# Two bit-linear FFN loops around attention: layer-norm sums on ScalarE, maxima over eight tiles, down-projection staggered by token tile

### What does this kernel compute?

```python
def act_quant(x):
    scale = 127.0 / jnp.clip(jnp.max(jnp.abs(x), axis=-1, keepdims=True), 1e-05)
    return jnp.clip(jnp.round(x * scale), -128, 127) / scale
def ffn(x):                       # w1: 4096x1024, w2: 1024x4096, ternary
    h = bit_linear(x, w1)         # act_quant(x) @ weight_quant(w1).T
    h = depthwise_conv1d(h)       # 3 taps along the tokens, with bias
    h = jax.nn.silu(h)
    return bit_linear(h, w2)      # act_quant over all 4096 of h
x = x + 0.5 * ffn(_layernorm(x))
x = x + attn(_layernorm(x))       # 16 heads of 64, relative position bias
x = x + 0.5 * ffn(_layernorm(x))
```

### What was edited?

- The layer norm's sum and sum of squares are taken by ScalarE with an accumulating output; GpSimd turns them into mean and inverse deviation. VectorE's bn_stats and bn_aggr leave the loop.
- VectorE no longer takes a maximum in each step, and ScalarE no longer writes absolute values for it. A reduction over eight (or four) stored hidden tiles at once, with absolute value, runs at steps 20, 23, 27, 30 and 34 of a group, followed by a merge with the running maximum. A run that wraps round the ring of 36 slots is split in two.
- The down-projection is done pair by pair for each token tile: the output tiles of a group start and end four steps apart, each over 16 steps, and are evicted one at a time.
- The first FFN no longer adds its input. ScalarE evicts its scaled output to `z1s`; the projection phase loads `x` and `z1s` for each of 32 tiles, adds them on VectorE, and stores the sums of the first 17 tiles to `x1s`.
- The second FFN still adds its input on VectorE.

```diff
+        self.z1s = nc.dram_tensor("z1s", [R1, D], F32).ap()
+        self.x1s = nc.dram_tensor("x1s", [R2 + 127, D], F32).ap()
...
-            self.ffn(ph, 8, R1, self.x0d, self.x1s, True)
+            self.ffn(ph, 8, R1, self.x0d, self.z1s, True)
...
+        def out_step(m):
+
+            return 32 + A + 16 + 4 * m
+
+        def out_at(n):
+            m, r = divmod(n - out_step(0), 4)
+            return m if r == 0 and 0 <= m < 8 * NG else None
+
+        def chunk(n):
+
+            out = []
+            for m in range(8 * NG):
+                p = n - (out_step(m) - 16)
+                if 0 <= p < 16:
+                    out.append((m, p))
+            return sorted(out, key=lambda mp: -mp[1])
+
+
+        MAXR = {20: (0, 8), 23: (8, 16), 27: (16, 24), 30: (24, 28), 34: (28, 32)}
+
+        def max_runs(g, c0, c1):
+
+            a = (32 * g + c0) % YR
+            k = min(c1 - c0, YR - a)
+            return [r for r in ((a, k), (0, c1 - c0 - k)) if r[1]]
+
+
+        mx_end = list(itertools.accumulate(
+            sum(len(max_runs(g, *r)) for r in MAXR.values()) for g in range(NG)))
+        LASTN = out_step(8 * NG - 1) + 1
...
-                    if o == 10 and 0 <= tg < NG:
-                        if startup and tg == 0:
-                            sync.wait_ge(ternd.h, ternd.at(2 * NC))
-                        for k in range(4):
-                            load_res(tg, 0, k)
-                    if o == A + 17 and 0 <= tg < NG:
-                        store_res(tg, 0)
-                        for k in range(4):
-                            load_res(tg, 1, k)
-                    if o == A + 1 and 0 <= tg - 1 < NG:
-                        store_res(tg - 1, 1)
+                    m = out_at(n)
+                    if m is not None:
+                        store_res(m)
+                    if not startup:
+                        m = out_at(n + 14)
+                        if m is not None:
+                            load_res(m)
...
-                    if s == 0:
-                        vector.wait_ge(xild.h, xild.at(16 * (i + 1)))
-                        vwait()
-                        for j in range(2):
-                            vector.bn_stats(sm["bn6"][:r, 6 * j:6 * j + 6],
-                                            xin[:r, 512 * j:512 * (j + 1)]
-                                            ).then_inc(vs.h, vs.up())
-                    elif s == 1:
-                        vwait()
-                        if i:
-                            vector.wait_ge(xcd.h, xcd.at(i))
-                            vector.wait_ge(rsd.h, rsd.at(i))
-                        vector.bn_aggr(sm["mv"][:r], sm["bn6"][:r, :12]
-                                       ).then_inc(bnd.h, bnd.up())
-                    elif s == 3:
+                    if s == 3:
...
+                def largest(g, c0, c1):
+
+                    if c0 == 0 and g:
+                        vector.wait_ge(mtd.h, mtd.at(g))
+                    vector.wait_ge(yd.h, yd.at(32 * g + c1))
+                    for a, k in max_runs(g, c0, c1):
+                        ys = big[:, o_y + 512 * a:o_y + 512 * (a + k)].rearrange(
+                            "p (c t) -> p t c", t=512)
+                        if c0 == 0 and a == (32 * g) % YR:
+                            vector.reduce_max(M, ys, axis=AX.X, apply_absolute_value=True
+                                              ).then_inc(mxd.h, mxd.up())
+                        else:
+                            vector.wait_ge(mxd.h, mxd.n)
+                            vector.reduce_max(Mk, ys, axis=AX.X,
+                                              apply_absolute_value=True
+                                              ).then_inc(mkd.h, mkd.up())
+                            vector.wait_ge(mkd.h, mkd.n)
+                            vector.tensor_tensor(M, M, Mk, AL.max
+                                                 ).then_inc(mxd.h, mxd.up())
...
-                    for xg, h, at in ((tg, 0, A + 16), (tg - 1, 1, A)):
-                        if o == at and 0 <= xg < NG:
-                            vector.wait_ge(mm2d.h, mm2d.at(32 * xg + 16 * (h + 1)))
-                            for k in range(4):
-                                m = 8 * xg + 4 * h + k
-                                vector.wait_ge(xrl[k].h, xrl[k].at(16 * (m // 4 + 1)))
-                                c = 4 * (xg % 2) + k
-                                vector.scalar_tensor_tensor(
-                                    xres[k], psA[:, 512 * k:512 * (k + 1)],
-                                    sm["e2"][:, c:c + 1], xres[k], AL.mult, AL.add
-                                ).then_inc(xod.h, xod.up())
+                    m = out_at(n)
+                    if m is not None and not startup:
+                        k, c = m % 4, 4 * ((m // 8) % 2) + m % 4
+                        vector.wait_ge(mm2d.h, mm2d.at(m + 1))
+                        vector.wait_ge(xrl[k].h, xrl[k].at(16 * (m // 4 + 1)))
+                        vector.scalar_tensor_tensor(
+                            xres[k], psA[:, 512 * k:512 * (k + 1)], sm["e2"][:, c:c + 1],
...
-                    if 0 <= n - 3 < NS:
-                        m = n - 3
-                        vector.wait_ge(yad.h, yad.at(m + 1))
-                        if m % 32 == 0:
-                            if m:
-                                vector.wait_ge(mtd.h, mtd.at(m // 32))
-                            if startup and m == 0:
+                    for dn, run in MAXR.items():
+                        mg, r = divmod(n - dn, 32)
+                        if r == 0 and 0 <= mg < NG:
+                            if startup and mg == 0 and run[0] == 0:
                                 vector.wait_ge(ternd.h, ternd.at(NC + 4))
-                            vector.tensor_copy(M, cv[m % 3][:, :]).then_inc(mxd.h, mxd.up())
-                        else:
-                            vector.wait_ge(mxd.h, mxd.n)
-                            vector.tensor_tensor(M, M, cv[m % 3][:, :], AL.max
-                                                 ).then_inc(mxd.h, mxd.up())
+                            largest(mg, *run)
                     if 4 <= o < 20 and 0 <= tg < NG:
...
+                def mm2_pair(m, p):
+
+                    g, h, k = m // 8, (m // 4) % 2, m % 4
+                    ps = psA[:, 512 * k:512 * (k + 1)]
+                    if h == 0:
+                        tensor.wait_ge(rqd.h, rqd.at(16 * g + p + 1))
+                    if p == 0:
+                        if m >= 4:
+                            tensor.wait_ge(xod.h, xod.at(m - 3))
+                        tensor.matmul(ps, self.neg[0:2, 0:1].broadcast_to([2, 128]),
+                                      cs16[0:2, 512 * h:512 * (h + 1)],
+                                      start=True, stop=False)
+                    for c in (2 * p, 2 * p + 1):
+                        ins = tensor.matmul(
+                            ps, yq[:, 512 * c + 128 * k:512 * c + 128 * (k + 1)],
+                            T2[:, 1024 * c + 512 * h:1024 * c + 512 * (h + 1)],
+                            start=False, stop=(c == NC - 1))
+                    if p == 15:
+                        ins.then_inc(mm2d.h, mm2d.up())
+                    elif h == 1 and k == 3:
+                        ins.then_inc(yqf.h, yqf.up())
 
...
-                    if s == 2:
-                        scalar.wait_ge(bnd.h, bnd.at(i + 1))
+                    if s == 0:
+                        scalar.wait_ge(xild.h, xild.at(16 * (i + 1)))
                         scalar.activation(xin[:r, :], xin[:r, :], AF.Identity,
-                                          bias=sm["mv"][:r, 0:1], scale=-1.0
+                                          accum_out=sm["ssum"][:r, 0:1]
+                                          ).then_inc(smd.h, smd.up())
+                    elif s == 1:
+                        scalar.wait_ge(mnd.h, mnd.at(i + 1))
+                        scalar.activation(xin[:r, :], xin[:r, :], AF.Identity,
+                                          bias=sm["mean"][:r, 0:1], scale=-1.0
                                           ).then_inc(xcd.h, xcd.up())
+                    elif s == 2:
+                        scalar.wait_ge(xcd.h, xcd.at(i + 1))
+                        if i:
+                            scalar.wait_ge(ltd.h, ltd.at(i))
+                        scalar.activation(q16[:r, :].bitcast(BF16), xin[:r, :], AF.Square,
+                                          accum_out=sm["ssq"][:r, 0:1]
+                                          ).then_inc(sqd.h, sqd.up())
                     elif s == 5:
                         scalar.wait_ge(fcd.h, fcd.at(i + 1))
...
-                    if 0 <= n - 3 < NS:
-                        m = n - 3
-                        scalar.wait_ge(yd.h, yd.at(m + 1))
-                        scalar.activation(cv[m % 3][:, :], yslot(m), AF.Abs
-                                          ).then_inc(yad.h, yad.up())
```

(144 more changed lines are left out.)

16 lines of the change are left out of this document (6 added, 10 removed).

### What did one profiled run look like?

The page is one execution under the profiler, slowest core; times in us unless marked ns, Lnnn a source line. Parts: engine busy times, 40 slices in busy tenths (PEclk is TensorE's granted clock), DMA queues, the critical chain, the costliest instruction groups (busy, mean ns, idle before and its releaser), DMA issues. The chain is left out here.

```text
span 3528.0 us, 53039 instructions; the slowest of 8 cores (3506.5 to 3528.0 us)
## 1 busy us (share of the span) xinstructions
PE 2864.4 (81%) x14312; PEld 1178.1 (33%) x14456; DVE 2195.6 (62%) x3335; ACT 2291.8 (65%) x2698; POOL 613.8 (17%) x827
## 2 busy tenths in 40 slices
PE   0266999999988973877779999999999973699998
PEld 0043444444433431333322222222222232434443
DVE  4778998999987933222224444444444434999894
ACT  1788766776774611222259999999999913776672
POOL 0012443443442200000000000000000000344320
PEclk9989999999998986999899999999999986999999
DMA  5700112111111025121221111112111061011011
GB/s 169 232 25 30 44 37 67 43 38 65 43 39 52 25 79 180 59 77 60 72 57 23 45 23 40 28 23 45 23 27 41 1 226 49 19 55 43 31 49 60
DMA packets 81437, 206.68 MB, mean 59 GB/s; under 512 B 11385, under 2 KB 23801, under 8 KB 79100
## 3 DMA queue, kind: packets, MB, share of 16 engines
q1 hardware_dynamic: 81148, 203.29, 19.1%
HBM read 157.10 MB, written 46.14 MB: 58 GB/s over the span
## 5 line engine op out<-in xcount | busy, mean ns | idle before, releaser
L1315 ACT ACTIVATE p3et<-p3sc 128x1230 bf16<-128x1230 f32 (+3 forms) x720 | 802.6, 1185 | 54.4 <-PE p3av L1283 46.2
L1283 PE MATMUL p3av<-p3et,p3vx 128*128 128x410 bf16 (+1 forms) x2560 | 601.7, 342 | 0.4 <-ACT p3et L1315 0.4
L1264 PE MATMUL p3sc<-p3qd,p3kd 64*128 64x410 bf16 (+1 forms) x2560 | 433.5, 337 | 89.8 <-ACT p3et L1315 57.1
L627 PE MATMUL f1psA<-T,f1big 128*128 128x512 fp8e4 x2048 | 490.4, 381 | 8.6 <-ACT f1big L826 6.8
L1244 DVE TENSOR_TENSOR p3sc<-p3sc,p3strip 128x410 f32<-128x410 f32 (+17 forms) x432 | 202.0, 467 | 322.5 <-PE p3sc L1264 321.8
L817 ACT ACTIVATE f1cv<-f1H,cbsb,cwsb 128x512 f32<-128x512 f32 x256 | 207.7, 811 | 251.8 <-DVE f1H L521 244.2
L1222 DVE RECIPROCAL p3rr<-p3av 64x410 f32<-64x410 f32 (+1 forms) x80 | 217.5, 2719 | 224.2 <-PE p3av L1283 224.2
L876 POOL COPY f1small<-f1H 128x2 f32<-128x2 f32 x224 | 232.2, 1037 | 634.7 <-DVE f1H L521 432.4
L1283 PEld LDWEIGHTS p3av<-p3et,p3vx 128*128 128x128 bf16 x2560 | 179.6, 98 | 345.3 <-issue 284.7
L627 PEld LDWEIGHTS f1psA<-T,f1big 128*128 128x128 f16 x2048 | 191.8, 98 | 258.5 <-issue 47.0
L653 PE MATMUL f1psM<-f1big,T 128*128 128x512 bf16 x981 | 238.8, 381 | 11.8 <-DVE f1H L521 9.0
(11 more groups left out here) (163 smaller groups left out, 4250.2 us busy)
## 6 DMA issues: line engine op xcount, KB each, us to landing
f1big<-w SPq DMA_DIRECT2D x64, 512.0 KB, 6.0
f1big<-x SPq DMA_DIRECT2D x64, 256.0 KB, 3.8
x1s<-f1big SPq DMA_DIRECT2D x64, 256.0 KB, 2.8
p2x<-x1s SPq DMA_DIRECT2D x32, 512.0 KB, 3.9
p3kd<-kscr SPq DMA_DIRECT2D x32, 512.0 KB, 7.2
f1xin<-x SPq DMA_DIRECT2D x31, 512.0 KB
p3qd<-qscr SPq DMA_DIRECT2D x32, 256.1 KB, 7.8
kscr<-p2kst SPq DMA_DIRECT2D x64, 128.0 KB, 1.9
```

The source lines that it names most:

```text
L627: ins = tensor.matmul(ps, yq[:, 512 * c + 128 * k:512 * c + 128 * (k + 1)], T2[:, 1024 * c + 512 * h:1024 * c + 512 * (h + 1)], start=Fals ...
L1264: ins = tensor.matmul(sc[n % 2][:, 512 * i:512 * i + qw], kd[s][p:p + 64, 128 * kt:128 * (kt + 1)], qd[s][p:p + 64, q0:q0 + qw], start=Tru ...
L1283: ins = tensor.matmul(av[b % 2][:, 0:qw], vx[h % 2][:, 128 * kt:128 * (kt + 1)], et[n % 3][:, QW * i:QW * i + qw], start=(t == 0 and i == ...
L1315: scalar.activation(dst[:, :, 0:qw], src[:, :, 0:qw], AF.Exp).then_inc(expd.h, expd.up())
```

### What were the times without the change?

| what | value |
|---|---|
| median of 3 runs (lowest, highest) | 3523.97 us (3522.8, 3526.97) |
| the profiled execution, its span | 3529.57 us, 3528.0 us (core 4) |
| cores | 3506.5 to 3528.0 us |
| busy over the span | TensorE 81%, VectorE 62%, ScalarE 65%, GpSimd 17% |
| first FFN, 550 to 1050 us | VectorE's last tap (L529) x125; busy in the last 100 us of it: TensorE 92.22, VectorE 93.13, ScalarE 69.62 |
| in it, 680 to 720 us | scale of the hidden tile (L521) x6 and x5 in 20 us each |
| projections, 1320 to 1360 us, weights loading | DMA 239 GB/s; TensorE busy 9.32 of 40 us |
| `p2x<-x1s`, load of a tile, x32 | 512 KB each, 3.9 us from issue to landing |

### Faster or slower?

The kernel now needs 7.5% more time.

The changed kernel took 3786.43 us (3784.38 to 3799.64) against 3523.39 us in the same session: a ratio of 1.075, 95% interval 1.073 to 1.077, 263 us slower. Some executions of any of these kernels are slower because the cores of one half of the chip, or of both, get a lower clock; times here are medians of the executions without that.

| stage (us) | before | after | difference |
|---|---|---|---|
| to the last output of the first FFN | 1305 | 1391 | +86 |
| from there to the first attention-value matmul (projections) | 507 | 632 | +125 |
| to the start of the second FFN | 1109 | 1109 | 0 |
| second FFN, with the layer norm ahead of its loop, to the end | 606 | 665 | +59 |
| a full group of the first FFN (mean of 7) | 129.1 | 139.0 | +9.9 |

The account below looks back on a forecast made before the run. TensorE and VectorE were taken to limit the FFN loops by turns, and a load-to-copy chain the projections. FFN terms of -85 us and projection terms of +112 gave net +27: 3551 us, 8 times in 10 within 3505 to 3592.

Parts of the forecast that it names:

- the first term: Both FFN loops: -74 in full groups, -15 in first groups, +8 layer-norm chain, -4 endings; sum -85 us.
- the slope of the estimate: Block maxima: 1,210 ns for 1,024 elements and 692 for 512 give 4.4 us for eight tiles.
- VectorE's sum: FFN maxima over 32 tiles: about 21 us against 22, moved out of requantising steps; layer-norm sums and first FFN's residual leave VectorE.
- the second load and the addition: Projections: second 512 KB adds 2.2 us, addition 1.2 us; 3.4 us for each of 28 tiles, +95.
- The weight-loading stretch: During weight loading, another 4 MB at 239 GB/s adds 17 us.
- A tile's wait: Projections: VectorE waits 4.3 us for each tile; a second 512 KB load adds 2.2 us.
- Shorter endings: Ends of the FFNs: shorter, -4 us.
- The gain per group: Full FFN groups: 8 of 11 us in seven of the first FFN, 6 in three of the second: -74.
- TensorE's pace: FFN loops: 3.64 us a step where TensorE limits, against 4.0; a 32-step group can lose at most some 11 us.
- the requantising stretch: FFN steps with requantising: VectorE is full and TensorE falls to 78; the 685 ns maximum per step goes.
- The first groups: First groups of the FFNs, less loaded on VectorE and ScalarE: -15 us.
- The stretch from the start of the second FFN to its first scaled hidden tile: Before the second FFN's loop: longer layer-norm chain, +8 us.

### Why was the prediction wrong?

It forecast 3551 us, 27 us slower, from two large terms: the FFN loops 85 us shorter, the projections 112 us longer. The kernel took 3786 us, 263 us slower. The direction was right, and for the projections nearly the size. But the first term had the wrong sign: the two FFNs became 145 us longer.

**The main cause.** The maximum over eight hidden tiles reads one fp32 element from each tile, 2 KB apart. The prediction gave it 4.4 us, worked out from two reductions over contiguous elements (692 ns for 512, 1,210 ns for 1,024). It took 7.19 us. With the same bytes read as neighbours (which gives wrong maxima, but the same amount of work) it took 4.41 us, just as worked out, and the whole kernel took 3643 to 3646 us instead of 3786. So the slope of the estimate was right for its own layout; the step that failed first was to carry it to a strided read. With these maxima as the only part of the change the kernel took 3644 us against 3526 before it, 118 us more, and with contiguous reads 3505 us. The distance alone is thus worth about 140 us in both settings. The Trainium skill ("Advanced Engine Details and Errata", section "SBUF Cachelines") says that SBUF has 16-byte lines, and that an access which goes to a different line each time is penalised. The trace agrees in direction: 1.76 ns an element (7.19 us over 4096) against 1.08. Only these two distances were run, so that the line is the reason is not shown.

**It would have been wrong without it, too.** With contiguous reads and all else of the change in place the kernel was still 120 us slower than before, some 52 us above the top of the stated range (3505 to 3592 us). The second step that failed is the gain in the loops, below.

**Why it cost so much.** The prediction counted VectorE's sum and put the maxima where no requantising runs. The sum was out: maxima of some 32 us a group stood for 21 before, and although the layer-norm sums and the residual had left VectorE, it was busy 122 us a group instead of 119 (four whole groups of the first FFN). And the work came in blocks. TensorE writes its up-projections by turns into two halves of one tile, and a half is free again only when VectorE has scaled what lies in it; that scaling stands behind a block in VectorE's order. In the changed kernel TensorE waited for it up to 3.5 us at a time, with the maxima as the only part of the change up to 6.3 us. In the changed kernel it stood idle for 17 us a group instead of 8, and was busy 123 us instead of 120 with the same matmuls: after some of the gaps its granted clock went to half for several microseconds (0.96 on average over the four groups, 1.00 before). How much of this is the longer sum and how much the blocks was not separated.

**The projections.** The step that the second load and the addition lengthen a chain that sets the pace was right: 112 us were forecast, 125 measured. Adding the residual in the loop again, with the projections as they were, gave 505.5 us for them instead of 632, and 3670 us in all instead of 3786. The weight-loading stretch grew by 19 us (17 forecast). A tile's wait grew by about 3 us where 2.2 were taken. TensorE's same matmuls were busy for 29 us more at a lower granted clock (0.80 against 0.88), which the sum had not; how much of that adds to the total is not shown.

**Shorter endings (-4 forecast).** They became longer, 79 to 91 us in the first FFN and 77 to 91 in the second. The stagger starts and ends each output tile later, so work is left for when no up-projection runs beside it. With contiguous maxima and the residual in the loop, undoing the stagger brought the endings from 88 us to 80 and 79, and took 11 us off the whole.

**The gain per group (8 and 6 us forecast).** With contiguous maxima and all else of the change it was 1.8 us in the first FFN (127.3 against 129.1), with contiguous maxima alone 3.3 (125.8). Two things in the working failed. TensorE's pace was taken as 3.64 us a step, 116 us a group, from a count of 11 steps in 40 us. But TensorE was busy 120 us of the 128 in four groups before the change, and 119 to 120.5 in every kernel with contiguous maxima: there were 8 us to win, not 11. And the blocks were given no price where they were put. From VectorE's timeline, mean of five groups in us:

| kernel | from a group's first requantising product to its last | from there to the next group's first |
|---|---|---|
| before | 66.3 | 61.8 |
| only the maxima in blocks, contiguous | 57.2 | 67.6 |
| only the maxima in blocks, 2 KB apart | 57.8 | 79.5 |
| the change with contiguous maxima | 61.2 | 65.7 |
| the change | 61.7 | 77.8 |

So the step that taking the maxima out shortens the requantising stretch was right, by 9 us with the maxima alone. The blocks took 6 us of it back behind that stretch when they were contiguous, and all of it and 9 us more when they were not.

The layer-norm sums on ScalarE relieved VectorE, but in the changed kernel it then waited 77 us in the first FFN for ScalarE's convolution tap, where before it waited 1: sums and means go between ScalarE and GpSimd, and the tap stands behind them in order. With contiguous maxima as the only other part of the change, taking the sums back to VectorE cut that wait from 67 to 12 us and the total by 11. So those sums cost 11 us instead of giving any.

**The small terms.** The first groups (-15 forecast) became 14 us longer in all, and 5 shorter with contiguous maxima. The stretch from the start of the second FFN to its first scaled hidden tile (+8 forecast) grew by 5.5 us.

**The sum of the parts.** Maxima alone +118, residual in the projections +116 to +118, stagger +11, layer-norm sums +11: some 257 us of 263. The last two were measured with contiguous maxima.

### What carries over to other kernels?

Take a reduction's price from a row with the same access pattern, not only the same element count. Where no such row exists, time the strided read first, or keep the elementwise maximum, which reads every tile along its own line. A layout in which the right maximum reads neighbours was not built here, and what writing the tiles that way would cost is not known. Before counting on a gain, read from the trace how long the engine that would become the limit is busy anyway: here 120 of 128 us. Work in long blocks on an engine that also frees another's buffers makes that other engine wait, so it needs slack at that place, not only on average. And before moving work into a phase that looks idle, look whether it stands on the load-to-copy chain that paces it.

### What was not expected of the hardware?

- A 128x512 result out of 4096 fp32 elements took 7.19 us at a distance of 2 KB and 4.41 us at none; with 2048 elements 3.68 and 2.28 us.
- A stop of TensorE of 2.9 us, in a stretch of otherwise full windows, was followed by a granted clock of 0.62 and 0.53 in two windows of 4 us.
- Two loads of 512 KB issued 0.4 us apart landed in 4.4 and 5.5 us (medians), where one alone took 3.9.
- In the changed kernel a stop of TensorE of 2.3 us left the granted clock full.
